# Softmax of the even head groups of a cross-attention: exp and sum by ScalarE straight from PSUM

## The chip, the cores and the metric

The program runs on all 8 cores of one Trainium2 chip. Each core computes its own 4 of the 32 batches; in the first stage every core also goes through all 32. The time is device microseconds of one execution, on the slowest core. The engines are called PE (TensorE, with PEld for its weight loads), DVE (VectorE), ACT (ScalarE), POOL (GpSimd) and SP (SyncE, which issues the DMAs).

## The reference, cut to what matters

The model has two layers, each an attention and a feed-forward part with residuals, on x of 32 x 128 x 1024. The change lies in the attention of the second layer:

```python
def _L1_xattn_ref(query, key, value, Wq, Wk, Wv, Wo):
    # DIM 1024, NUM_HEADS 32, NUM_KV_HEADS 8, HEAD_DIM 32
    q = (query @ Wq).reshape(b, sq, NUM_HEADS, HEAD_DIM).transpose(0, 2, 1, 3)
    k = (key @ Wk).reshape(b, sk, NUM_KV_HEADS, HEAD_DIM).transpose(0, 2, 1, 3)
    v = (value @ Wv).reshape(b, sk, NUM_KV_HEADS, HEAD_DIM).transpose(0, 2, 1, 3)
    k = jnp.repeat(k, rep, axis=1)
    v = jnp.repeat(v, rep, axis=1)
    scale = HEAD_DIM ** (-0.5)
    scores = jnp.einsum('bhqd,bhkd->bhqk', q, k) * scale
    probs = jax.nn.softmax(scores, axis=-1)
    out = jnp.einsum('bhqk,bhkd->bhqd', probs, v)
    out = out.transpose(0, 2, 1, 3).reshape(b, sq, DIM)
    return out @ Wo
```

Softmax goes over the 128 keys of one head. All is fp32; large products are made of three passes over high and low parts (`product`, L87 to L91).

## The kernel before, in words

**Three stages.** Stage one (`layer0_attention`, up to about 1080 us) is the first layer's attention. Stage two (`layer0_ffn_layer1_heads`, L884) makes for each of the core's 4 batches the first feed-forward part, and then the heads of the second attention. Stage three (`layer1_out_and_ffn`, L1702) is the output projection and the last feed-forward part. Between stages the semaphores are taken over anew, so stage three starts when every engine is through with stage two.

**Turns and steps.** In stage two `schedule` (L1029) gives each engine the same list of turns. In a turn five batches are under way at once: `before` (its last group), `i` (its softmax), `qk` (its q projection and its keys), `ffn` (its feed-forward part) and `first` (its layer norm and turn). Batch `i` = 0 to 3 is what this text calls turn 0 to 3; turns 2 and 3 have no `ffn`, and turn 3 no `qk`. A turn has 10 steps (STEPS, L1027), and in each step every engine issues its pieces in a written order. Nothing is planned by costs: an engine waits where the next piece of its list is not ready.

**The softmax of a batch.** The 32 heads are 8 groups of REP = 4 heads that share keys. A group g is one tile of 128 queries x 512 columns (4 heads x 128 keys).

- PE: `score(i, g)` (L1227) writes it to one of two PSUM banks, `score_bank[g % 2]`. Groups 0 and 1 come in step 0, group s + 1 in step s. A bank is free again when its reader has signalled: `s_less`, the subtraction.
- DVE: `less_max(i, g)` (L1630) takes each head's maximum out of PSUM (L1633) and subtracts it into `prob[:, g % 4]` in SBUF (L1639). Groups 0 and 1 in step 0, group s in step s.
- ACT: `exp_scores(i, g)` (L1417) makes exp in place, with the factor 32^-0.5 as its scale (L1419), in step g.
- DVE: `invert_sum(i, g)` (L1643), in step g + 1: the four sums (L1645) and their reciprocals (L1650).
- POOL: multiplies `prob` by the reciprocals (L1119).
- PE: `turn_probs(i, g)` (L1238, L1245) transposes it in step g + 3 to `turn_bank`; ACT's `copy_probT` (L1427) takes it to SBUF; four such groups are weighed with the values by `weigh_values` (L1248, L1259), and `copy_out` (L1432) brings the result to `o_sb`, which SP stores (L1076). The next `copy_out` first waits until the last store has landed.

**What else stands in the lists.** ACT, step 0: exp of group 0, then `copy_query` (L1338), `high_h2` (L1384, the high part of the normed x2, which the q projection needs), `copy_queryT`. ACT in the other steps: `tanh_z` (L1348) behind exp of group 2; `exp_picked` (L1352), `copy_q` (L1408) and `high_k` (L1401) in step 4, behind exp of group 4 and `copy_probT`; `copy_mix` (L1367) behind exp of group 6; in step 7 `copy_out`, exp of group 7, `copy_probT` of group 4, `high_qT` (L1414). In the steps 3, 4, 5 and 7 exp stands ahead of `copy_probT`, in the others behind it. DVE: `add_bu1` and `low_h2` (L1525) in step 0, `gelu` in 1, `learn` (L1577) in 2, `pick` in 3, `low_k` (L1540) in step 5 and after step 9, `gates` in 6, `add_ffn` (L1620, makes x2) and `low_qT` (L1532) in 8. PE: `make_q` (L1195) in steps 2 to 5, `up_values` (L1184) in 7.

**The weights of stage three.** In turn 3 SP waits until the last q projection is done (`q_ready`, L1066), and then issues eight DMAs of 1 MB each (L1069). The store of batch 2's output is issued behind them.

Of the kernel before, what the change touches and what calls it, by code (L numbers as in the profile page):

```python
# [19 lines left out]
ALU = mybir.AluOpType  # L20
ACT = mybir.ActivationFunctionType
AX = mybir.AxisListType

P = 128
# [5 lines left out]
HALF = 512  # L30
# [7 lines left out]
H1, KV1, D1 = 32, 8, 32  # L38
REP = H1 // KV1
# [844 lines left out]
def layer0_ffn_layer1_heads(nc, sems, w, ffn_weights, wide_weights, next_raw, next_loaded, keep, rows, x1_dram, kv_dram, x2_dram, o_dram):  # L884
# [6 lines left out]
    with ExitStack() as ctx:  # L891
# [6 lines left out]
        def signal(name, n):  # L898
            return Signal(sem(name), n)
# [13 lines left out]
        NG = KV1  # L913
# [98 lines left out]
        s_less = signal("s_less", NG)  # L1012
        s_exped = signal("s_exped", NG)
        s_summed = signal("s_summed", NG)
# [119 lines left out]
        def _(pe):  # L1134
# [92 lines left out]
            def score(i, g):  # L1227
                if g % 4 == 0:
                    need(pe, qT_low, i, g // 4 + 1)
                    need(pe, k_low, i, g // 4 + 1)  # L1230
                if g >= 2:
                    need(pe, s_less, i, g - 1)
                else:
                    need(pe, s_less, i.before(1), NG - 1 + g)
                product(nc, score_bank[g % 2][:, :], [m[:, g] for m in qT], [m[:, g] for m in k_diag],
                        True, True).then_inc(s_ready.sem, 1)
# [74 lines left out]
        def _(act):  # L1311
# [93 lines left out]
            def copy_q(i, half):  # L1405
                need(act, q_ready, i, half + 1)
                need(act, q_turned, i.before(1), 2)
                nc.scalar.copy(q[:, half * HALF:(half + 1) * HALF], q_bank[half][:, :]).then_inc(q_copied.sem, 1)  # L1408
# [8 lines left out]
            def exp_scores(i, g):  # L1417
                need(act, s_less, i, g + 1)
                nc.scalar.activation(prob[:, g % 4], prob[:, g % 4], ACT.Exp, scale=float(D1) ** -0.5).then_inc(s_exped.sem, 1)  # L1419
# [74 lines left out]
        def _(dve):  # L1494
# [135 lines left out]
            def less_max(i, g):  # L1630
                need(dve, s_ready, i, g + 1)
                sv = score_bank[g % 2][:, :].rearrange("p (r k) -> p r k", r=REP)
                nc.vector.tensor_reduce(s_max[g % 2][:, :], sv, AX.X, ALU.max).then_inc(s_maxed.sem, 1)  # L1633
# [3 lines left out]
                else:  # L1637
# [3 lines left out]
                                        ALU.subtract).then_inc(s_less.sem, 1)  # L1641

            def invert_sum(i, g):  # L1643
                need(dve, s_exped, i, g + 1)
                nc.vector.tensor_reduce(s_sum[g % 2][:, :], prob[:, g % 4].rearrange("p (r k) -> p r k", r=REP),  # L1645
                                        AX.X, ALU.add).then_inc(s_summed.sem, 1)
                need(dve, s_summed, i, g + 1)
# [410 lines left out]
```

## Time and profile before

| | us |
|---|---|
| Median of 3 runs | 1404.36 |
| All three runs | 1401.78, 1404.36, 1589.52 |
| The profiled execution, as timed | 1401.48 |
| Its span (first to last instruction, slowest core, core 4) | 1399.7 |
| Spans of its 8 cores | 1388.8 to 1399.7 |

The profile is of one execution on the slowest core. Its times count from the start of the span; 1.8 us of the timed execution lie outside it. A busy time is the sum of the engine's instructions; they overlap by some tenths of a us, so an instruction's row can be longer than the distance to the next one's start.

### The profile page before, as it was taken

To read this page: it belongs to the slowest core of one execution; us is meant where nothing else is said; L and a number is where in the kernel's file an instruction comes from. 1 tells how busy PE (TensorE), PEld (TensorE's weight loads), DVE (VectorE), ACT (ScalarE), POOL (GpSimd) and SP (SyncE) were. 2 spreads that over 40 slices of the span, in tenths; PEclk is the share of its full clock that TensorE was granted. 3 is DMA by queue.
4 is the path that set the end of the run, shared out by engine and by line. 5 is a ranking of instruction groups with operands and counts; after the bars stand their busy time and mean duration, and the time that the engine had idled before them with its cause. 6 is when DMAs were issued, how large, how long until landed. Compare 5 with 4: busy or idle time off the path is not lost. (4 is left out here: it accounts for less than half of the span.)

```text
span 1399.7 us, 19396 instructions; the slowest of 8 cores (1388.8 to 1399.7 us)
## 1 busy us (share of the span) xinstructions
PE 1284.0 (92%) x6442; PEld 957.8 (68%) x6442; DVE 1153.0 (82%) x1573; ACT 942.0 (67%) x1561; POOL 990.5 (71%) x771
## 2 busy tenths in 40 slices
PE   4899999999999999999999999999895588983898
PEld 2577777777777777777777777777674466651686
DVE  4899999999999999999999999999732678983612
ACT  4587787878878878787787878877642446654410
POOL 2589999899999999999999899998852213232210
PEclk9999999999999999999999999999996699996999
DMA  4766566655545565555455555547514201054020
GB/s 128 143 142 145 151 144 129 128 113 126 130 106 106 125 129 124 106 137 120 106 111 130 128 115 121 136 91 174 101 53 134 85 30 37 25 179 181 0 75 30
DMA packets 166183, 156.57 MB, mean 112 GB/s; under 512 B 11842, under 2 KB 145796, under 8 KB 164804
## 3 DMA queue, kind: packets, MB, share of 16 engines
q1 hardware_dynamic: 166084, 155.33, 46.6%
q8 instruction: 52, 0.85, 0.3%
q14 instruction: 47, 0.39, 0.1%
HBM read 78.74 MB, written 9.44 MB: 63 GB/s over the span
## 5 line engine op out<-in xcount | busy, mean ns | idle before, releaser
L435 POOL TENSOR_TENSOR a_q_T_lo<-a_q_T_raw,a_q_T_hi 128x512 fp32r<-128x512 f32 x256 | 328.9, 1285 | 60.9 <-ACT a_q_T_raw L675 60.9
L507 PE MATMUL a_qT_and_c<-a_k_expT,a_ctxT 128*128 128x512 f32 x512 | 266.8, 603 | 4.9 <-issue 4.2
L427 POOL TENSOR_TENSOR a_q_sm<-a_q_sm,a_q_inv 128x1024 f32<-128x1024 f32 x128 | 246.3, 1924 | 8.0 <-DVE a_q_inv L790 8.0
L674 ACT CAST a_q_T_hi<-a_qT_and_c 128x512 fp32r<-128x512 f32 x256 | 149.8, 585 | 99.1 <-PE a_qT_and_c L515 96.2
L660 ACT ACTIVATE a_k_exp<-a_k_bank,a_k_neg 128x1024 f32<-128x1024 f32 x126 | 141.2, 1121 | 46.7 <-DVE a_k_neg L766 46.6
L515 PEld LDWEIGHTS a_qT_and_c<-a_ident,a_q_sm 128*128 128x128 f32 x1024 | 125.6, 143 | 67.4 <-issue 59.0
L766 DVE TENSOR_REDUCE a_k_neg<-a_k_bank 128x1 f32<-128x1024 f32 x126 | 150.2, 1192 | 19.9 <-PE a_k_bank L91 19.9
L786 DVE TENSOR_REDUCE a_q_sum<-a_q_sm 128x16 f32<-128x1024 f32 x128 | 153.7, 1201 | 13.4 <-ACT a_q_sm L665 13.4
L780 DVE TENSOR_TENSOR a_q_sm<-a_q_wide,a_q_neg 128x1024 f32<-128x1024 f32 x128 | 156.7, 1224 | 4.4
L777 DVE TENSOR_REDUCE a_q_neg<-a_q_wide 128x16 f32<-128x1024 f32 x128 | 150.6, 1176 | 10.5 <-PE a_q_wide L91 10.5
L515 PE MATMUL a_qT_and_c<-a_ident,a_q_sm 128*128 128x128 f32 x1024 | 155.4, 274 | 2.0 <-ACT a_q_T_raw L675 2.0
L772 DVE STREAM_TRANSPOSE a_k_blocks<-a_k_exp 128x1024 f32<-128x1024 f32 x128 | 154.7, 1227 | 0.2
L89 PE MATMUL a_k_bank<-a_ctx_hi,a_wkT_hi 128*128 128x512 f32 x252 | 131.0, 520 | 24.1 <-ACT a_k_exp L660 13.1
L675 ACT COPY a_q_T_raw<-a_qT_and_c 128x512 f32<-128x512 f32 x256 | 152.5, 596 | 0.0
L665 ACT ACTIVATE a_q_sm<-a_q_sm 128x1024 f32<-128x1024 f32 x128 | 136.3, 1065 | 5.0 <-DVE a_q_sm L780 5.0
L89 PE MATMUL a_q_wide<-a_wqT_hi,a_xn_hl_hi 128*128 128x512 f32 x256 | 112.0, 438 | 0.7 <-DVE a_q_sm L780 0.7
L507 PEld LDWEIGHTS a_qT_and_c<-a_k_expT,a_ctxT 128*128 128x128 f32 x512 | 89.8, 191 | 24.3 <-issue 11.1
L90 PE MATMUL a_q_wide<-a_wqT_lo,a_xn_hl_hi 128*128 128x512 f32 x256 | 101.6, 397 | 0.0
L91 PE MATMUL a_q_wide<-a_wqT_hi,a_xn_hl_lo 128*128 128x512 f32 x256 | 101.3, 396 | 0.0
L91 PE MATMUL a_k_bank<-a_ctx_hi,a_wkT_lo 128*128 128x512 f32 x252 | 101.2, 402 | 0.0
L91 PE MATMUL a_o_bank<-a_q_T_hi,a_mix_hl_lo 128*128 128x512 f32 x256 | 100.7, 393 | 0.0
L90 PE MATMUL a_k_bank<-a_ctx_lo,a_wkT_hi 128*128 128x512 f32 x252 | 100.6, 399 | 0.0
(274 smaller groups left out, 2899.7 us busy)
## 6 DMA issues: line engine op xcount, KB each, us to landing
a_k_expT<-a_k_blocks SPq DMA_DIRECT2D x512, 128.0 KB, 3.2
a_ctx_raw<-in_ctx_dram SPq DMA_DIRECT2D x32, 512.0 KB, 7.7
a_x<-in_x_dram SPq DMA_DIRECT2D x32, 512.0 KB, 6.8
a_ctxT<-in_ctx_T_dram SPq DMA_DIRECT2D x32, 512.0 KB, 5.0
b_wq_raw<-in_L_xattn_Wq_dram SPq DMA_DIRECT2D x8, 512.0 KB, 11.4
wo_raw<-in_L_xattn_Wo_dram SPq DMA_DIRECT2D x4, 1024.0 KB, 11.2
sign_raw<-in_L_ffn_sign_dram SPq DMA_DIRECT2D x4, 1024.0 KB, 20.7
x_scratch<-a_o SPq DMA_DIRECT2D x4, 512.0 KB, 2.6
```

The source lines that it names most:

```text
L89: nc.tensor.matmul(out, lhs[0], rhs[0], start=first, stop=False)
L90: nc.tensor.matmul(out, lhs[0], rhs[1], start=False, stop=False)
L91: return nc.tensor.matmul(out, lhs[1], rhs[0], start=False, stop=last)
L427: nc.gpsimd.tensor_tensor(sm, sm, q_inv[n % 2][:, :].unsqueeze(2).to_broadcast([P, 2 * H0, D0]), ALU.mult).then_inc(q_normed, 1)
L435: nc.gpsimd.tensor_tensor(lo, raw, hi.bitcast(F32), ALU.subtract).then_inc(q_low, 1)
L507: nc.tensor.matmul(c_bank[:, :], ctxT[i % 2][:, m], k_expT[i % 2][:, m], start=(m == 0), stop=(m == KT - 1)).then_inc(c_step, 1)
L515: mm = nc.tensor.transpose(qT_bank[:, t * P:(t + 1) * P], q_sm[s // 2 % NPAIR][:, at:at + P], ident[:, :])
L675: nc.scalar.copy(raw, qT_bank[:, :]).then_inc(q_stored, 1)
L772: nc.vector.transpose(k_blocks[i % 2][:, :, t], k_exp[t % NKE][:, :].rearrange("p (b n) -> p b n", n=QUAD)).then_inc(k_turned, 1)
L777: nc.vector.tensor_reduce(q_neg[n % 2][:, :], qv, AX.X, ALU.max, negate=True).then_inc(q_maxed, 1)
L780: nc.vector.tensor_tensor(q_sm[n % NPAIR][:, :].rearrange("p (h d) -> p h d", d=D0), qv, q_neg[n % 2][:, :].unsqueeze(2).to_broadcast([P, ...
L786: nc.vector.tensor_reduce(q_sum[n % 2][:, :], q_sm[n % NPAIR][:, :].rearrange("p (h d) -> p h d", d=D0), AX.X, ALU.add).then_inc(q_summed, 1)
```

## The change

Groups with an even number (0, 2, 4, 6) go another way. DVE takes their maximum with its sign turned (`negate=True`) and nothing more. ACT then makes exp in four activations of 128x128, one for each head, straight from the score bank, with the negated maximum as bias (a [128, 1] pointer) and the sum of the head as accumulated output in `s_sum`; only the last of the four signals. So the subtraction (L1639) and the sum (L1645) of even groups go. Odd groups keep their way, with an addition of the negated maximum. The factor 32^-0.5 is taken to `copy_q` (L1408), and so lies in the scores already. The signals `s_less` and `s_summed` count the odd groups only. The score of an even group waits for exp of two groups before (and so the bank is held until then), the maximum of an even group waits for the same, and exp of an even group waits for its maximum, for the turn of the group that had its place in `prob`, and for the reciprocal two groups before.

```diff
-        s_less = signal("s_less", NG)
+        s_less = signal("s_less", NG // 2)
-        s_summed = signal("s_summed", NG)
+        s_summed = signal("s_summed", NG // 2)
...
-                if g >= 2:
-                    need(pe, s_less, i, g - 1)
+                if g % 2 == 0:
+                    need(pe, s_exped, i if g >= 2 else i.before(1), (g - 1) % NG)
                 else:
-                    need(pe, s_less, i.before(1), NG - 1 + g)
+                    need(pe, s_less, i if g >= 2 else i.before(1), (g - 1) // 2 if g >= 2 else NG // 2)
...
-                nc.scalar.copy(q[:, half * HALF:(half + 1) * HALF], q_bank[half][:, :]).then_inc(q_copied.sem, 1)
+                nc.scalar.mul(q[:, half * HALF:(half + 1) * HALF], q_bank[half][:, :], float(D1) ** -0.5).then_inc(q_copied.sem, 1)
...
             def exp_scores(i, g):
-                need(act, s_less, i, g + 1)
-                nc.scalar.activation(prob[:, g % 4], prob[:, g % 4], ACT.Exp, scale=float(D1) ** -0.5).then_inc(s_exped.sem, 1)
+                if g % 2:
+                    need(act, s_less, i, (g + 1) // 2)
+                    nc.scalar.activation(prob[:, g % 4], prob[:, g % 4], ACT.Exp).then_inc(s_exped.sem, 1)
+                    return
+                need(act, s_maxed, i, g + 1)
+                need(act, p_turned, i if g >= 4 else i.before(1), (g - 3) % NG)
+                need(act, s_inverted, i if g >= 2 else i.before(1), (g - 1) % NG)
+                for r in range(REP):
+                    part = slice(r * P, (r + 1) * P)
+                    op = nc.scalar.activation(prob[:, g % 4, part], score_bank[g % 2][:, part], ACT.Exp,
+                                              bias=s_max[g % 2][:, r:r + 1], accum_out=s_sum[g % 2][:, r:r + 1])
+                op.then_inc(s_exped.sem, 1)
...
             def less_max(i, g):
                 need(dve, s_ready, i, g + 1)
+                if g % 2 == 0:
+                    need(dve, s_exped, i if g >= 2 else i.before(1), (g - 1) % NG)
                 sv = score_bank[g % 2][:, :].rearrange("p (r k) -> p r k", r=REP)
-                nc.vector.tensor_reduce(s_max[g % 2][:, :], sv, AX.X, ALU.max).then_inc(s_maxed.sem, 1)
+                nc.vector.tensor_reduce(s_max[g % 2][:, :], sv, AX.X, ALU.max, negate=True).then_inc(s_maxed.sem, 1)
+                if g % 2 == 0:
+                    return
...
-                                        ALU.subtract).then_inc(s_less.sem, 1)
+                                        ALU.add).then_inc(s_less.sem, 1)
...
             def invert_sum(i, g):
                 need(dve, s_exped, i, g + 1)
-                nc.vector.tensor_reduce(s_sum[g % 2][:, :], prob[:, g % 4].rearrange("p (r k) -> p r k", r=REP),
-                                        AX.X, ALU.add).then_inc(s_summed.sem, 1)
-                need(dve, s_summed, i, g + 1)
+                if g % 2:
+                    nc.vector.tensor_reduce(s_sum[g % 2][:, :], prob[:, g % 4].rearrange("p (r k) -> p r k", r=REP),
+                                            AX.X, ALU.add).then_inc(s_summed.sem, 1)
+                    need(dve, s_summed, i, (g + 1) // 2)
```

## Rows read from the trace of the kernel before

**Rows 1.** The page: the span, and each engine's busy time, share and instructions.

```profile
span 1399.7 us, 19396 instructions; the slowest of 8 cores (1388.8 to 1399.7 us)
...
PE 1284.0 (92%) x6442; PEld 957.8 (68%) x6442; DVE 1153.0 (82%) x1573; ACT 942.0 (67%) x1561; POOL 990.5 (71%) x771
```

**Rows 2.** Windows, one a turn: start and end, length, busy time (instructions) of each engine.

```profile
core 4: us, PE busy (x) PEld busy (x) DVE busy (x) ACT busy (x) POOL busy (x), PEclk, DMA share, GB/s
1142.40:1182.70 40.30, 35.49 (x181) 26.72 (x181) 36.39 (x78) 22.44 (x46) 11.84 (x13) 0.96 0.04 14
1182.70:1220.10 37.40, 33.09 (x157) 23.36 (x157) 34.96 (x76) 21.76 (x44) 9.48 (x12) 0.91 0.10 36
1220.10:1251.50 31.40, 27.16 (x144) 20.72 (x144) 24.68 (x46) 19.38 (x35) 8.28 (x8) 0.95 0.39 127
1251.50:1283.50 32.00, 15.96 (x74) 7.77 (x74) 16.52 (x32) 10.73 (x19) 8.31 (x8) 0.79 0.55 197
```

**Rows 3.** Waits from 1138 to 1280: engine and line waited for, total, times, longest.

```profile
ACT b_prob L1419 <- DVE b_prob L1639: 40.6, 23, 4.4
...
PE b_turn L1245 <- ACT b_probT L1427: 15.9, 13, 5.4
```

**Rows 4.** Timelines of DVE and ACT, start of turn 1: start, length, instruction.

```profile
1182.74 0.69 DVE L1633 TENSOR_REDUCE b_s_max<-b_score 128x4 f32<-128x512 f32 x1
...
1185.73 1.28 DVE L1525 TENSOR_TENSOR b_hT_lo<-b_q,b_hT_hi 128x512 fp32r<-128x512 f32 x2
...
1184.19 0.63 ACT L1419 ACTIVATE b_prob<-b_prob 128x512 f32<-128x512 f32 x1 [0.95 <-DVE b_prob L1639]
1184.73 0.19 ACT L1338 COPY b_query<-b_wide 128x64 f32<-128x64 f32 x1
```

**Rows 5.** Timeline of DVE, the rest of turn 1; in brackets idle time before, and releaser.

```profile
1189.55 0.68 DVE L1633 TENSOR_REDUCE b_s_max<-b_score 128x4 f32<-128x512 f32 x1
...
1191.96 1.20 DVE L1577 SCALAR_TENSOR_TENSOR b_z<-b_zt,b_z 128x256 f32<-128x256 f32 x1 [0.20 <-ACT b_zt L1348]
...
1203.89 2.79 DVE L1540 TENSOR_TENSOR b_k_diag_lo<-b_out,b_k_diag_hi 32x512 fp32r<-32x512 f32 x4 [0.59 <-ACT b_k_diag_hi L1401]
...
1207.44 0.69 DVE L1639 TENSOR_TENSOR b_prob<-b_score,b_s_max 128x512 f32<-128x512 f32 x1
1208.05 0.67 DVE L1645 TENSOR_REDUCE b_s_sum<-b_prob 128x4 f32<-128x512 f32 x1
...
1212.31 0.66 DVE L1645 TENSOR_REDUCE b_s_sum<-b_prob 128x4 f32<-128x512 f32 x1
...
1213.57 1.28 DVE L1620 SCALAR_TENSOR_TENSOR b_x<-b_wide,b_gate,b_xh 128x1024 f32<-128x1024 f32 x1 [0.39 <-issue]
```

**Rows 6.** Timeline of PE, end of turn 1.

```profile
1212.87 1.08 PE L1245 MATMUL b_turn<-b_ident,b_prob 128*128 128x128 f32 x4 [1.90 <-ACT b_probT L1427]
```

**Rows 7.** Timeline of SP's queue, turns 2 and 3.

```profile
1239.05 3.21 SPq L1069 DMA_DIRECT2D wo_raw<-in_L_xattn_Wo_dram  x4
...
1254.07 0.33 SPq L1076 DMA_DIRECT2D o_scratch<-b_o  x1
```

**Rows 8.** Timeline of ACT, end of turn 3.

```profile
1270.65 0.58 ACT L1432 COPY b_o<-b_out 128x512 f32<-128x512 f32 x1 [4.93 <-DMA o_scratch<-b_o]
```

**Rows 9.** ACT, the nearest forms: one by line (stage one), then timelines of both stages.

```profile
L690 ACT ACTIVATE a_mix_hl_raw<-a_o_bank,a_k_inv 128x128 f32<-128x128 f32 x128 | 37.4, 400 | 0.0
...
503.79 1.17 ACT L690 ACTIVATE a_mix_hl_raw<-a_o_bank,a_k_inv 128x128 f32<-128x128 f32 x4
...
1200.55 0.51 ACT L1352 ACTIVATE b_picked<-b_picked,b_peak 128x256 f32<-128x256 f32 x1
1200.96 0.19 ACT L1352 ACTIVATION_READ_ACCUMULATOR b_picked<-b_picked,b_peak 128x1 f32 x1
1201.06 0.57 ACT L1408 COPY b_q<-b_q 128x512 f32<-128x512 f32 x1
```

**Rows 10.** Timeline of ACT, turn 1: exp of group 4.

```profile
1199.55 0.63 ACT L1419 ACTIVATE b_prob<-b_prob 128x512 f32<-128x512 f32 x1 [2.33 <-DVE b_prob L1639]
```

## The prediction

> **What bounds the kernel now.** Times are us from the start of the profiled execution unless said otherwise. The page comes first [rows 1]: PE is busy for 92% of the span and DVE for 82%, but that is a mean over three stages. The change touches only the second, some 140 us long. So the next view is the busy time in windows, one for each of its four turns (a turn is the stretch in which one batch goes through its softmax) [rows 2]. In turns 0 and 1 DVE is busy for 36.4 of 40.3 and 35.0 of 37.4 us, and PE for 35.5 and 33.1: two engines near their limit at once. In turn 2 both have a little room. In turn 3 DVE has 16.5 of 32.0 us and the DMA share is 0.55: something else ends that turn.
>
> The list of waits says who is late [rows 3]: exp waits for the subtraction 23 times, 40.6 us in total, and PE waits 15.9 us for the copies of the turned probabilities. That makes DVE the pacemaker of the group chain. But a wait of ACT is no loss in itself, so I looked at what PE does meanwhile in the timelines.
>
> - Start of a turn [rows 4]: DVE takes the maximum of group 0 at 1182.74, ACT's exp starts at 1184.19, and query's copy, on which the FFN branch hangs, is queued behind it at 1184.73.
> - Middle: PE runs its q projection, scores and turns nearly without a hole (33.1 of 37.4 us with the holes at both ends [rows 2]); a faster DVE gets no result out of it sooner.
> - End of a turn [rows 5, 6]: DVE reaches x2 (L1620) at 1213.57 and PE waits 1.90 us for a copy that stands behind the exp of group 7. This end is DVE's, and it starts the next turn. Turn 0 shows the same pattern some 40.4 us earlier.
> - Turn 3 [rows 7, 8]: SP issues 8 MB of weights at 1239.05, once the q projection of the last batch is done; the store of batch 2's output goes behind them at 1254.07, and ACT stands for 4.93 us until it has landed, at 1270.65. Behind that copy come exp of group 7, the rest of the stage and all of stage three.
>
> So the end is set by: when is the last q projection done (PE), plus the DMA time of 31.6 us (1270.65 less 1239.05), plus an unchanged tail. What the change gains in turn 3 ahead of 1270.65 only makes ACT's wait longer.
>
> **What is removed, added, moved.** Of 32 groups, 16 change.
>
> *DVE, removed for an even group:* the subtraction (0.69 long; the next row starts 0.61 later, 1207.44 to 1208.05 [rows 5]) and the sum, 0.67 long, which with its dependent reciprocal behind it holds DVE for 0.71. That is 1.32 us a group, 5.3 a turn, 21 in all. No gain can be more than 21.
>
> *ACT, added for an even group:* one exp of 128x512 out of SBUF (start to next start 0.54, 1184.19 to 1184.73 [rows 4]) becomes four of 128x128 out of PSUM with a pointer bias and an accumulator. No row shows just this. The nearest ones: four activations of 128x128 out of PSUM with a pointer scale take 1.17 together, one alone 0.40 (128 of them, 37.4 us busy), so (1.17 - 0.40) / 3 = 0.26 from start to start [rows 9]. The accumulator's read is its own instruction of 0.19, and the next starts 0.10 after it (1200.96 to 1201.06 [rows 9]). 4 x (0.26 + 0.10) = 1.44. From above, nothing overlapping: 4 x (0.40 + 0.19) = 2.36. From below, with the reads hidden: 1.04. I take 1.44, because both rows it is made of show the overlap: 0.90 more for a group, 14 us of ACT in all. The result is there 1.5 us after the start, against 0.63.
>
> The row for the pointer form is 0.26 from start to start. The Trainium skill ("ScalarE: Activation LUTs", What ACT_TABLE_LOAD costs) puts such an ACTIVATE at about 280 ns + 0.833 ns an element with about 93 ns of overlap, an estimate of 0.29 here. By that the group would cost 1.56 and each turn's start would slip 0.12 more, some 0.4 us over three turns. The row decides.
>
> The same page (Rules for kernel authors) sends max, add and multiply to VectorE, not to ScalarE, which speaks against moving the subtraction and sum. By the rows the pure exchange is 1.32 us off DVE for 0.90 on ACT, in turns where ACT is busy 22 of 40 us; the bias is a part of an exp that runs anyway.
>
> *Other edits:* the negated maximum and the addition in place of the subtraction have the shape of what they replace: 0, with 0.05 a group as the limit in either direction. The scale goes from exp into q's copy: eight copies of 128x512 that now carry a constant, 0 each, at most 0.1 (0.8 in all), beneath DVE's low part of k. SP, POOL and the DMAs issue the same things.
>
> *Waits:* PE's score of group g+2 now needs the whole exp of an even group g instead of its subtraction; queued behind that score are the turns, the q projection and all later PE work. ACT's exp now itself waits for the prob slot and for the reciprocal two groups back; both come in the order of DVE and PE well before, so 0.
>
> **The sum.** Turn 1, from its start, every step against the row of before:
>
> 1. Maximum 0 is done at 1183.42, exp 0 starts at 1183.45 and is passed at 1184.89, against 1184.73: query's copy is 0.16 late. DVE isn't; `low_h2` still starts by 1185.73 [rows 4].
> 2. Behind it the sum of group 0 is gone (0.70): with some 0.1 from `low_h2`, maximum 2 (1189.55 now) is 0.8 earlier, done at 1189.4. Exp 2 takes to 1190.9 and the tanh behind it 0.4, so `learn` starts at 1191.34 instead of 1191.96 [rows 5]: 0.62 earlier. The rest of that step's gain is idle time of DVE.
> 3. Sum 2 is gone (0.70): maximum 4 is 1.32 earlier. Exp 4 starts at 1197.5 instead of 1199.55 [rows 10] (its subtraction is gone too) and is passed at 1198.94 instead of 1200.09: 1.15 earlier. ACT's unbroken row of copies behind it (probabilities, picked exp, q, k's high part) brings this to k's low part, for which DVE waits: 1202.74 instead of 1203.89.
> 4. Subtraction 6 is gone (0.61): group 7's subtraction is 1.76 earlier, and so exp 7, the copy that PE stood for [rows 6], sum 7 and x2. That sum 6 is gone gives nothing, since sum 7 (1212.31) needs exp 7.
>
> So 1.76, and up to 2.0 if x2's 0.39 of idle time [rows 5] goes as well. With turn 0 the same: 3.6 for both. Of the 10.6 us taken off DVE in two turns, a third arrives.
>
> Turn 2 up to the last q projection: only the start counts, then PE runs through. Exp of group 0 is passed 0.16 later than now, and score 2 and h's high part wait for it: +0.2. The 4 us of DVE time saved there fall into its wait for k's high part, which is PE's.
>
> Turn 3: about 0.7 less for each pair of groups, hidden by the 4.93 us wait: 0. If that cover were gone, it would be up to 2.5 us of gain.
>
> Total: -3.6 + 0.2 = -3.4. The profiled execution took 1401.48 (its span 1399.7): 1398.1. The median of the runs shown, 1404.36, is 2.9 above that execution and the lowest run 0.3 above; I add the half, 1.5: **1399.6 us**.
>
> **Rivals.**
> *A. DVE's time comes off in full.* If the turns were DVE's from end to end, each would give 5.3: -10.6, so 1392.4. For it: 36.4 of 40.3 us busy. Against it: PE is as full, and DVE already waits for ACT at k's low part and at `learn`.
> *B. Nothing arrives.* PE's time fills the turns and a DVE that is early only waits: 0, so 1403.0. For it: PE's unbroken middle. Against it: PE's wait of 1.90 us at the end of turn 1, behind exp 7.
> *C. The first exp of a turn becomes the bound (slower).* Place: exp of group 0, with query's copy and h's high part queued behind it on ACT, and PE's q projection behind those. It decides from 1.28 us a group on (0.74 from 1183.45 to 1184.19, which the subtraction gives back, plus 0.54). At 2.36 each of three turns starts 1.1 later, and on ACT's lengthened list the ends have nothing to give: +3.3, so 1406.3. For it: no row shows this form; exp 0 waits 0.95 for DVE, with all of the next turn behind it. Against it: both rows show overlap.
>
> **How the numbers follow.** The forecast has 0.58, A 0.13, B 0.15, C 0.14. The range of 8 in 10 reaches towards A and to C's price: 1393.0 to 1406.3. The forecast's own range is 1397 to 1402, from the activation at 1.04 to 1.6. Two per cent, about what a measurement of this kernel can tell from no change, is 28 us. Faster than that would need more than the 21 us that DVE loses in all, slower more than twice ACT's 14 us on the path: 0.01 each, 0.98 within.
>
> **What would show it.** In the profile after: four b_prob activations and four reads for an even group, 1.3 to 1.6 us from the first start to the next instruction; DVE without 16 subtractions and 16 sums, but with new idle time at L1577 and L1540; the distance from turn 0's first maximum (where its window begins, 1142.40 [rows 2]) to the first weight DMA 3 to 4 us shorter than the 96.7 now; ACT's wait for the o_scratch store longer than 4.93, and 31 to 32 us between first weight DMA and its end; the tail behind it as now. The prediction is wrong if the weight DMAs don't come earlier (B or C), if they come 8 us or more earlier (A), or if stage one or three has moved.

## The result, and the profile after

| us | before | after |
|---|---|---|
| Median of 12 runs each | 1403.63 | 1397.42 |
| Lowest | 1399.48 | 1396.06 |
| Span of the profiled execution | 1399.7 (core 4) | 1396.2 (core 2) |
| Spans of its 8 cores | 1388.8 to 1399.7 | 1381.9 to 1396.2 |

The ratio is 0.9965, with a 95% interval of 0.9953 to 0.9977: 4.9 us less, between 3.2 and 6.6. It is not the quotient of the medians, since it leaves out the slow runs (1425.97, 1436.15 and 1589.52 before; 1529.81 after, where four cores had a granted clock of 0.85 to 0.88 and the others 0.96 to 0.97). The forecast was 1399.6, 3.4 us under a time before of 1403.0; it lies 2.2 us above what was measured, and its range of 1393.0 to 1406.3 holds it.

The page of the kernel after (core 2):

```profile
span 1396.2 us, 19492 instructions; the slowest of 8 cores (1381.9 to 1396.2 us)
...
PE 1279.6 (92%) x6442; PEld 955.2 (68%) x6442; DVE 1135.0 (81%) x1541; ACT 956.6 (69%) x1673; POOL 990.8 (71%) x771
```

Against [rows 1] DVE lost 18.0 us (1153.0 to 1135.0), ACT gained 14.6, and 4.9 arrived. Over the four turns below DVE lost 21.8, so the 21 of the prediction is there; in the other stages the two profiled cores differ by 3.8 the other way. The same turns as in [rows 2], by windows (start and end, length, busy time of PE, PEld, DVE, ACT, POOL, then granted clock, DMA share, GB/s):

```profile
core 2: us, PE busy (x) PEld busy (x) DVE busy (x) ACT busy (x) POOL busy (x), PEclk, DMA share, GB/s
1142.70:1180.50 37.80, 33.57 (x181) 25.47 (x181) 30.48 (x70) 26.30 (x74) 11.92 (x13) 1.00 0.04 15
1180.50:1215.50 35.00, 30.21 (x157) 21.43 (x157) 29.11 (x67) 25.38 (x73) 9.53 (x12) 1.00 0.10 38
1215.50:1247.60 32.10, 28.65 (x144) 21.63 (x144) 19.66 (x37) 22.96 (x63) 8.32 (x8) 0.90 0.38 124
1247.60:1276.80 29.20, 14.54 (x74) 7.58 (x74) 11.55 (x24) 14.19 (x47) 8.35 (x9) 0.82 0.55 215
```

Turns 0 and 1 are 37.8 and 35.0 us long; they were 40.3 and 37.4. In turn 1 DVE was busy for 94% and is for 83%; it has room now. The granted clock has moved too: from 0.96 and 0.91 to 1.00 in turns 0 and 1, and from 0.95 to 0.90 in turn 2. Both are looked at below.

ACT at the start of turn 1, and rows from its middle (start, length; in brackets the idle time before and what ended it):

```profile
1181.25 0.37 ACT L1427 ACTIVATE b_prob<-b_score,b_s_max 128x128 f32<-128x128 f32 x1 [0.23 <-DVE b_s_max L1645]
1181.51 0.19 ACT L1427 ACTIVATION_READ_ACCUMULATOR b_prob<-b_score,b_s_max 128x1 f32 x1
1181.61 0.36 ACT L1427 ACTIVATE b_prob<-b_score,b_s_max 128x128 f32<-128x128 f32 x1
...
1182.54 0.21 ACT L1427 ACTIVATION_READ_ACCUMULATOR b_prob<-b_score,b_s_max 128x1 f32 x1
1182.63 0.22 ACT L1338 COPY b_query<-b_wide 128x64 f32<-128x64 f32 x1
...
1194.43 0.37 ACT L1427 ACTIVATE b_prob<-b_score,b_s_max 128x128 f32<-128x128 f32 x1 [0.90 <-DVE b_s_max L1645]
...
1195.82 0.60 ACT L1437 COPY b_probT<-b_turn 128x512 f32<-128x512 f32 x1
...
1197.82 2.34 ACT L1401 CAST b_k_diag_hi<-b_out 32x512 fp32r<-32x512 f32 x4 [0.42 <-PE b_out L1223]
```

One head is an activation and a read, and the next head starts 0.36 later, then 0.34. Four take 1.38, from 1181.25 to 1182.63; 1.44 was predicted from two other rows. So query's copy starts 0.12 later than in [rows 4], in place of 0.16, counted from the turn's first maximum (1180.52 here, 1182.74 there).

DVE in the rest of turn 1, as in [rows 5]:

```profile
1189.04 0.43 DVE L1587 SCALAR_TENSOR_TENSOR b_z<-b_zt,b_z 128x256 f32<-128x256 f32 x1 [1.07 <-ACT b_zt L1348]
...
1193.70 0.69 DVE L1645 TENSOR_REDUCE b_s_max<-b_score 128x4 f32<-128x512 f32 x1
...
1200.20 2.79 DVE L1550 TENSOR_TENSOR b_k_diag_lo<-b_out,b_k_diag_hi 32x512 fp32r<-32x512 f32 x4 [2.73 <-ACT b_k_diag_hi L1401]
...
1206.60 0.69 DVE L1653 TENSOR_TENSOR b_prob<-b_score,b_s_max 128x512 f32<-128x512 f32 x1
...
1207.99 0.69 DVE L1660 TENSOR_REDUCE b_s_sum<-b_prob 128x4 f32<-128x512 f32 x1 [0.61 <-ACT b_prob L1420]
1208.71 0.18 DVE L1665 RECIPROCAL b_s_inv<-b_s_sum 128x4 f32<-128x4 f32 x1
1208.92 1.28 DVE L1630 SCALAR_TENSOR_TENSOR b_x<-b_wide,b_gate,b_xh 128x1024 f32<-128x1024 f32 x1
```

To see where the 2.4 us of a turn come from, count rows from that first maximum in both kernels (before: core 4, with [rows 5, 10] and the three rows here; after: core 2):

```profile
1198.11 0.68 DVE L1633 TENSOR_REDUCE b_s_max<-b_score 128x4 f32<-128x512 f32 x1
...
1210.89 0.69 DVE L1639 TENSOR_TENSOR b_prob<-b_score,b_s_max 128x512 f32<-128x512 f32 x1
...
1220.17 0.69 DVE L1633 TENSOR_REDUCE b_s_max<-b_score 128x4 f32<-128x512 f32 x1
```

| us after the turn's first maximum | before | after | less | predicted |
|---|---|---|---|---|
| `learn` starts | 9.22 | 8.52 | 0.70 | 0.62 |
| ACT starts exp of group 4 | 16.81 | 13.91 | 2.90 | 2.05 |
| ACT has passed exp of group 4 | 17.35 | 15.30 | 2.05 | 1.15 |
| `low_k` starts | 21.15 | 19.68 | 1.47 | 1.15 |
| subtraction (after: addition) of group 7 | 28.15 | 26.08 | 2.07 | 1.76 |
| x2 starts | 30.83 | 28.40 | 2.43 | 1.76, up to 2.0 |
| the next turn's first maximum | 37.43 | 35.00 | 2.43 | 1.76, up to 2.0 |

The steps are the predicted ones, two of them larger. Exp of group 4 starts 0.85 earlier than forecast. Most of this is `learn` itself, by its line in the kernel before and then in the one after (duration in ns: least, median, most):

```profile
L1577 DVE SCALAR_TENSOR_TENSOR b_z<-b_zt,b_z x4: 421/813/1202, 1091.8 to 1192.0; 128x256 f32<-128x256 f32 x4
```

```profile
L1587 DVE SCALAR_TENSOR_TENSOR b_z<-b_zt,b_z x4: 420/425/426, 1092.6 to 1189.0; 128x256 f32<-128x256 f32 x4
```

It took 1.20 in turns 0 and 1 before and takes 0.42 now, 0.78 less. DVE has no idle row between the start of `learn` and the maximum of group 4 in either kernel, so this arrives there in full: 6.15 us before (1191.96 to 1198.11) and 4.66 after (1189.04 to 1193.70), 1.49 less, of which 0.78 is `learn` and 0.70 the sum of group 2. What changed beside `learn` is POOL's multiplication, first before (core 4), then after (core 2):

```profile
1191.84 1.04 POOL L1119 TENSOR_TENSOR b_prob<-b_prob,b_s_inv 128x512 f32<-128x512 f32 x1 [2.82 <-DVE b_s_inv L1650]
```

```profile
1188.05 1.04 POOL L1119 TENSOR_TENSOR b_prob<-b_prob,b_s_inv 128x512 f32<-128x512 f32 x1 [2.10 <-DVE b_s_inv L1665]
```

Before, `learn` began at 1191.96 [rows 5], 0.12 after POOL, and lay beside it; now it begins at 1189.04, when POOL's row is all but over. Behind that ACT's list gives part back: high part of k waits 0.42 for PE (1197.82 above), a row that had no wait, and starts 2.00 after exp of group 4 is passed, where it was 1.43 (1200.09 to 1201.52). At x2 the 0.39 of idle time [rows 5] is gone.

At the end of turn 3, SP's queue and ACT's copy in the kernel after (core 2), as in [rows 7, 8]:

```profile
1235.75 3.20 SPq L1069 DMA_DIRECT2D wo_raw<-in_L_xattn_Wo_dram  x4
...
1250.32 23.57 SPq L1076 DMA_DIRECT2D o_scratch<-b_o  x2
```

```profile
1264.18 0.58 ACT L1442 COPY b_o<-b_out 128x512 f32<-128x512 f32 x1 [2.65 <-DMA o_scratch<-b_o]
```

From turn 0's first maximum (1142.70) to the first weight DMA are 93.05 us; they were 96.65. ACT's wait for the store is not longer than 4.93 but 2.65.

### The profile page after: what moved, and what is told of

It reads as the page before. It is cut to its first block and busy times, and to the rows that moved or that the text cites. A ratio compares the mean times of both kernels' runs of the same rounds, so it can differ in the third digit from the quotient of the medians.

```text
span 1396.2 us, 19492 instructions; the slowest of 8 cores (1381.9 to 1396.2 us)
## 1 busy us (share of the span) xinstructions
PE 1279.6 (92%) x6442; PEld 955.2 (68%) x6442; DVE 1135.0 (81%) x1541; ACT 956.6 (69%) x1673; POOL 990.8 (71%) x771
## 5 line engine op out<-in xcount | busy, mean ns | idle before, releaser
L660 ACT ACTIVATE a_k_exp<-a_k_bank,a_k_neg 128x1024 f32<-128x1024 f32 x126 | 141.3, 1121 | 42.2 <-DVE a_k_neg L766 42.2
## 6 DMA issues: line engine op xcount, KB each, us to landing
wo_raw<-in_L_xattn_Wo_dram SPq DMA_DIRECT2D x4, 1024.0 KB, 10.6
```

## One core is not eight: the three stretches on all cores

The rows so far are of one core. The same stretches were read on all eight, in both kernels and in all experiments. "Last stretch" is from turn 2's first maximum to the first weight DMA, T0 to W the whole from turn 0's first maximum to that DMA (us).

| kernel | turn 0 | turn 1 | last stretch | T0 to W |
|---|---|---|---|---|
| before | 40.4 (one 41.2) | 37.45 | 18.85 on 5 cores, 20.4 on 3 | 96.7 to 98.3, mean 97.4 |
| after | 37.83 | 35.02 | 20.2 to 20.5 | 93.05 to 93.4 |
| e0_after | 37.83 | 35.01 | 20.2 to 20.5 | 93.1 to 93.3 |
| e5_pe_kept_busy | 37.83 | 35.01 | 19.04 | 91.8 to 92.0 |
| e6_two_o | 37.83 | 35.02 | 20.2 to 20.5 | 93.1 to 93.4 |
| e7_both | 37.83 | 35.02 | 19.04 | 91.9 |
| e1_g0_via_dve | 38.67 | 35.47 | 19.5 on 6, 20.4 on 2 | 93.7, 94.6 |
| e2_only_g6 | 39.7 (two 40.3) | 36.5 to 36.7 | 18.85 on 4, 20.4 on 4 | 95.2 to 97.2 |
| e3_only_g0 | 39.6 to 40.4 | 36.25 to 36.5 | 19.03 (one 20.5) | 95.3 to 96.3 |
| e4_all_via_act | 42.2 to 42.4 | 36.2 (one 39.9) | 21.2 (one 22.6) | 99.5 to 103.5 |
| e8_scale_moved_only | 40.4 (two 41.2) | 37.44 | 18.86 | 96.7 (two 97.5) |
| e9_three_more_exps | 40.35 (two 41.2) | 36.7 to 37.4 | 20.4 to 20.7 (one 21.7) | 97.5 to 98.7 |
| e10_dve_sums_too | 38.8 (two 39.6) | 35.6 (two 36.6) | 19.5 to 20.5 | 93.9 to 96.7 |
| e11_before_with_both | 40.4 (two 41.2) | 37.45 | 18.85 on 5, others 19.4, 20.7, 20.7 | 96.7 to 98.5, mean 97.4 |

The spread within a line of this table goes largely with the granted clock, read on every core in windows of 3 us, and of 0.5 us where it fell. In e2 and e3 turn 0 is 39.7 and 39.6 on the cores where the clock stays at 1.00 throughout it (six and one), and 40.0 to 40.4 on the others, where it falls near the end of the turn. In e10 the two cores with 39.5 and 39.6, and then 36.6, are the two where it falls at 28.5 us and again at 42.

Is a part of the gain in turns 0 and 1 the higher clock in the windows above? The rows say no. Before, the clock falls in turn 0 on all eight cores: on seven 31.5 to 32.0 us after the first maximum, behind the start of x2 (30.7), on core 6 at 29.8, and x2 starts at 30.7 there too. After it starts at 28.1, so the whole gain is there before the clock falls. From x2 to the next turn's first maximum are 9.71 us on the seven cores and 9.72 after; on core 6 they are 10.51, and that is its 41.2. In turn 1 these are 6.60 us on all eight cores before and after, and turn 1 before is 37.45 both on cores 1, 4 and 6, where the clock falls inside it, and on the five where it does not. Core 4's half clock is shown further below; core 0 at the same place:

```profile
1211.00:1214.00 3.00, 1.74 (x13) 1.32 (x13) 2.57 (x5) 2.98 (x7) 1.95 (x2) 1.00 0.01 3
1214.00:1217.00 3.00, 2.22 (x10) 1.42 (x10) 2.94 (x7) 1.41 (x3) 0.83 (x3) 1.00 0.44 175
```

So the two turns gave 2.57 and 2.43, together 5.0, where 3.6 was forecast. The last stretch grew by 1.4 to 1.6 against the five cores of before, where +0.2 was forecast. One miss of 1.4 and one of 1.2 the other way: between the profiled cores the sum is -3.6, forecast -3.4. Over all eight cores it is -4.2 in the mean (97.4 to 93.2), since three cores had the long last stretch before.

## The experiments

### Where the last stretch lost 1.4

My theory after the result: TensorE's clock. Windows of 3 us (columns as above) around the start of turn 2, for the kernel before (core 4), after (core 2), and e5 below (core 1):

```profile
1213.00:1216.00 3.00, 3.00 (x13) 2.61 (x14) 2.61 (x5) 2.43 (x5) 1.51 (x2) 0.50 0.12 45
1216.00:1219.00 3.00, 3.00 (x10) 2.15 (x9) 2.93 (x8) 1.79 (x5) 1.12 (x4) 0.54 0.33 132
1219.00:1222.00 3.00, 1.85 (x17) 1.02 (x16) 2.92 (x5) 2.05 (x3) 0.00 (x0) 1.00 0.00 0
```

```profile
1212.00:1215.00 3.00, 1.15 (x7) 0.50 (x5) 2.92 (x7) 1.37 (x3) 1.12 (x4) 1.00 0.12 48
1215.00:1218.00 3.00, 2.40 (x12) 1.77 (x16) 2.47 (x4) 2.77 (x11) 0.00 (x0) 0.53 0.00 0
1218.00:1221.00 3.00, 3.00 (x17) 1.64 (x10) 2.36 (x5) 2.10 (x5) 1.04 (x1) 0.90 0.27 49
```

```profile
1210.30:1213.30 3.00, 2.67 (x14) 1.82 (x12) 2.92 (x7) 1.37 (x3) 1.12 (x4) 1.00 0.08 30
1213.30:1216.30 3.00, 2.60 (x19) 1.30 (x18) 2.38 (x4) 2.78 (x11) 0.00 (x0) 1.00 0.00 0
1216.30:1219.30 3.00, 3.00 (x14) 2.42 (x14) 2.79 (x7) 2.49 (x9) 1.04 (x1) 1.00 0.71 235
```

The kernel before has it on a core with the long last stretch too (core 2, same view):

```profile
1214.00:1217.00 3.00, 3.00 (x13) 1.72 (x6) 2.93 (x7) 2.34 (x5) 0.00 (x0) 0.50 0.24 76
```

0.50 is the lower of the two levels, 1.2 GHz. In the kernel before, on core 4, it lay at 1213 to 1219, behind the 1.90 us that PE stood for a copy [rows 6], and the clock was whole again before `turn_h2`'s transposes. In the kernel after PE is idle later, for 2.13 us ahead of those transposes, and runs them at half clock (PE's timeline, core 2):

```profile
1215.60 1.97 PE L1191 MATMUL b_q<-b_ident,b_h 128*128 128x128 f32 x8 [2.13 <-ACT b_h L1376]
1217.50 1.58 PE L1259 MATMUL b_out<-b_probT,b_kv 128*32 128x512 f32 x8
```

Eight transposes take 1.97, and the products behind them 1.58; at full clock they are 1.09 and 1.06 (e5 below). They lie ahead of the high part of the normed x2 and so of the q projection. On all eight cores of the kernel before, a last stretch of 18.85 goes with a clock that fell earlier (cores 1, 4, 6) or not at all (0, 3), and 20.4 with one that fell behind the start of turn 2 (2, 5, 7). After, it falls within 1.5 us of that start on all eight.

**e5_pe_kept_busy** puts eight products of a resident weight into the `wide` bank, which nobody reads in turn 2, ahead of these transposes. (This and the products in e7 and e11, the extra activations in e9 and the extra sums in e10 are dead work: their results are used nowhere.)

```diff
+                    if qk is not None and ffn is None and s == 0:
+                        for _ in range(8):
+                            nc.tensor.matmul(wide[:, 0:HALF], wq[0][:, 0, 0:P], wq[0][:, 0, 0:HALF], start=True, stop=True)
                     if qk is not None:
                         if s == 0:
                             turn_h2(qk)
```

> Eight products of 128x512 into the idle bank wide go ahead of turn 2's (the only turn with qk and no ffn) transposes, in PE's 2.1 us of waiting for h. Theory (clock): the last stretch is 1.4 us longer after the change because PE idles before turn 2 and its granted clock is at the half for the next 3 us, in which it is on the path; with the products the clock stays at 1.0 and the last stretch is 18.9 to 19.1, turns 0 and 1 as in the changed kernel, the time 1.4 us less. Rival (exp of group 0 is what delays turn 2): the stretch stays at 20.3, or grows by what the products overrun, up to 0.5.

**e0_after**, the kernel after unchanged, ran beside it for comparison.

> The changed kernel once more, on the chip of the three runs beside it. Three stretches of stage two are compared throughout: turn 0 and turn 1 (from one turn's maximum of group 0 to the next's), and the last stretch, from turn 2's maximum of group 0 to the first weight DMA. The profiles in hand give 40.4, 37.45 and 18.85 (20.4 on three of eight cores) before, and 37.8, 35.0 and 20.2 to 20.5 after. Expected again: 37.8, 35.0, 20.3, and 0.9965 times the kernel before.

PE of e5 (core 1), the products and the same transposes:

```profile
1211.44 2.09 PE L1294 MATMUL b_wide<-wide_weights 128*128 128x512 f32 x8
1213.82 1.09 PE L1191 MATMUL b_q<-b_ident,b_h 128*128 128x128 f32 x8 [0.28 <-ACT b_h L1379]
1214.84 1.06 PE L1259 MATMUL b_out<-b_probT,b_kv 128*32 128x512 f32 x8
```

The granted clock stays at 1.00 on all eight cores, from turn 0 to the first weight DMA, the transposes take 1.09, and the last stretch is 19.04 on all of them in place of 20.2 to 20.5, within what was expected. So the clock is shown to be the cause of all but 0.19 of the loss, and 0.19 fits the late exp of group 0 that was predicted as +0.2. In the time the expected 1.4 us can't be told: e5 0.9969 [0.9954, 0.9984] against before, e0 0.9977 [0.9963, 0.9990] (1397.57 and 1397.88).

### Where the end of turn 3 stands

**e6_two_o** gives `copy_out` a second buffer, so that it doesn't wait for the last store; **e7_both** is e5 and e6 together.

```diff
-        o_sb = sb("o", [P, 2, HALF])
+        o_sb = [sb(f"o{p}", [P, 2, HALF]) for p in range(2)]
...
-                need(act, o_out, i.before(1), 1)
-                nc.scalar.copy(o_sb[:, n], out_bank[:, :]).then_inc(o_copied.sem, 1)
+                need(act, o_out, i.before(2), 1)
+                nc.scalar.copy(o_sb[i.odd][:, n], out_bank[:, :]).then_inc(o_copied.sem, 1)
```

> Two o_sb buffers, so that copy_out of batch 3 no longer waits for the store of batch 2's output. Theory (the last weight DMAs and the store behind them set the end of stage two): ACT's wait of 0.8 to 5.6 us for the store goes and stage three begins some 2 to 5 us earlier on those cores; the three stretches stay at 37.8, 35.0 and 20.3. Rival (stage three is held by the weights anyway, or the contention for DMA goes into its loads): stage three begins earlier but ends within 1 us of the changed kernel.

> Both edits. If the two are independent the gains add: 1.4 us from the products and 2 to 5 us from the buffer, so 3 to 6 us under the changed kernel. If the weights' arrival is the next bound, the buffer's part shrinks and the sum is some 2 us.

Before, ACT's wait for the store was 4.9 us on core 4, 1.6 to 3.5 on five cores and none on two, where ACT waited 1.3 for PE instead; after, none on one core and 0.9 to 5.6 on the others; in e6 and e7 there is none. From the first weight DMA to that copy pass 27.9 to 31.6 us before, 26.9 to 31.4 after, 26.2 to 28.0 in e6. Stage three begins 2.1 us earlier in the mean than in e0 (its first DMA is 131.9 after T0, against 134.0), the low end of what was expected, and 1.3 of that is gone again by the end (118.8 against 117.5 from there). Times: e6 1396.02, ratio 0.9959 [0.9942, 0.9976]; e7 1394.17, 0.9945 [0.9930, 0.9959]. By its median e7 is the best version found (e0 ran beside it: 1397.88, 0.9977 [0.9963, 0.9990]); the two intervals don't touch. It is 3.7 us under e0, inside the 3 to 6 expected.

**e11_before_with_both** asks whether e7's gain is the products' and the buffer's own: both put into the kernel before.

> The kernel before the change, with the eight products and the second o_sb of e7 and nothing of the softmax change. It measures what the change is worth once the clock and the store no longer cover anything: e7 runs with turns of 37.8 and 35.0 and a last stretch of 19.04. Theory (the change gains 2.6 and 2.4 us in turns 0 and 1, and its loss in turn 2 was the clock's alone): turns 40.4 and 37.45, last stretch 18.85 on all eight cores, so T0 to the first weight DMA 96.7 against e7's 91.9, 4.8 us; the time 0.998 to 0.999 of the kernel before. Rival (e7's gain is the products' and the buffer's own): its time is within 1 us of e7's.

1401.29 against 1404.00, ratio 0.9987 [0.9978, 0.9997]. So they are worth 0.13% in the kernel before, and 0.32% on top of the change (0.9945 against 0.9977). The change is worth 0.23% in e0's runs, 0.35% in the result, and 0.42% with both in place (0.9945 against 0.9987, each against the kernel before beside it); with intervals of 0.1% and more on each, only the order is sure. T0 to W is 97.4 in the mean in e11 and 91.9 in e7, 5.5 us. From W to ACT's copy are 28.0 to 28.2 us in e11 and 26.2 to 28.0 in e7: up to 1.8 that the change gains in turn 3 once no store covers it, where "up to 2.5" was forecast. One part of the expectation missed: the last stretch was to be 18.85 on all eight cores, and was 20.7 on two and 19.4 on a third. The half clock still reaches into turn 2 on the two cores with 20.7, ends just ahead of it on the third, and lies earlier in turn 1 on two more. The products prevent the half clock in the kernel after, not on every core of this one.

### Which group gives what

The same code, with the set of groups that go through ACT as the only thing changed (after: 0, 2, 4, 6).

```diff
+        VIA_ACT = (2, 4, 6)     # e1; e2: (6,); e3: (0,); e4: all eight; e8: none
+        VIA_DVE = [g for g in range(NG) if g not in VIA_ACT]
...
-                if g % 2:
-                    need(act, s_less, i, (g + 1) // 2)
+                if g in VIA_DVE:
+                    need(act, s_less, i, VIA_DVE.index(g) + 1)
```

> Groups 2, 4 and 6 go through ACT, group 0 as before. Compared by the three stretches (changed kernel 37.8, 35.0, 20.3; before 40.4, 37.45, 18.85 or 20.4). Theory (the prediction's step 1 is a small loss, sum 0 a gain that is lost again at the wait for tanh): turns 0 and 1 within 0.3 of the changed kernel. The last stretch stays at 20.3 if it is the clock, and goes back to 18.9 if exp of group 0 delays it.

> Only group 6 goes through ACT. The prediction's step 4 alone: its subtraction is off DVE ahead of group 7, which is 0.6 us in each of turns 0 and 1: 39.8 and 36.85. Rival: the whole gain sits there, since PE fills the middle: 38 and 35.2. If nothing arrives, 40.4 and 37.45.

> Only group 0 goes through ACT. By the prediction the start slips 0.1 and the sum of group 0 is off DVE: 0.7 us at most of gain in turns 0 and 1 if DVE is the pace there, 0 if the rest of the turn takes it up. I expect 39.6 to 40.4 and 36.8 to 37.45. The last stretch tells whether exp of group 0 by itself gives the 1.5 us (then 20.3) or not (then 18.85 or 20.4 as the clock falls).

> All groups as before the change, but with the factor moved to q's copy, the negated maximum and the addition. By the prediction these cost nothing: turns 0 and 1 at 40.4 and 37.45, last stretch 18.85 or 20.4, within 0.2.

- e8 has the scale in q's copy, the negated maximum and the addition, and no group through ACT: 40.4, 37.44 and 18.86, the lengths of before (1402.94, before 1403.18, one run each). The edits put down at 0 cost 0.
- e2, group 6 alone, takes 0.7 off turn 0 and 0.75 to 0.95 off turn 1. Step 4 of the prediction said 0.61. On two cores turn 0 gained only 0.1, with the half clock in it.
- e3, group 0 alone, takes 1.0 to 1.2 off turn 1, where 0.65 was expected at the most: a miss. Off turn 0 it takes 0.8 on the one core without the half clock, and nothing to 0.4 on the others. Its last stretch is 19.03 on seven cores, 0.18 over before: the late first exp by itself.
- e1, all but group 0, is 0.84 and 0.46 longer than after. I had expected 0.3 at the most: a miss. Group 0's missing sum does carry through to the end of the turn, as step 2 had it.

One run each: e1 1399.69, e2 1399.09, e3 1400.25, with before at 1400.18. Single times are too coarse for these; the stretches decide.

### The other way round: more on ACT, less off DVE

**e4_all_via_act** sends all eight groups through ACT.

> All eight groups go through ACT. DVE loses twice as much (2.6 us per pair of groups), ACT gains 0.84 for each odd group. If DVE's time is what a turn is made of, turns 0 and 1 shrink by another 2.5. By the path's theory the end of a turn hangs on exp 7, which becomes 0.84 longer while its subtraction (0.61 to 0.72) goes, and ACT's list grows by 3.4: turns 0 and 1 within 0.8 of the changed kernel (37 to 38.6 and 34.2 to 35.8).

Turn 0 became 42.2, longer than before, where 37 to 38.6 was expected: a miss. Turn 1 became 36.2, where 34.2 to 35.8 was expected: over the range, but 1.2 shorter than before. The time is 1406.77 against 1400.18, one run each. Its waits in turn 0 (core 1: engine and line that waited, for what; total, times, longest):

```profile
DVE b_k_diag_lo L1553 <- ACT b_k_diag_hi L1404: 5.3, 1, 5.3
...
PEld b_score L89 <- ACT b_prob L1430: 2.2, 2, 1.9
...
ACT b_k_diag_hi L1404 <- PE b_out L1225: 1.7, 1, 1.7
PE b_score L89 <- ACT b_prob L1430: 1.5, 1, 1.5
```

With no group left to DVE, each bank is held until ACT has passed its exp, and PE's next score waits for ACT. But that is so in turn 1 as well, where DVE waits the same 5.3 us for k's high part. What sets the turns apart is the granted clock. The same nine us of turn 0 and turn 1 on core 1, then of turn 1 on core 4:

```profile
1146.00:1155.00 9.00, 7.18 (x17) 4.70 (x18) 6.64 (x20) 5.60 (x29) 3.04 (x3) 0.65 0.01 3
1188.40:1197.40 9.00, 7.49 (x33) 4.71 (x34) 6.67 (x20) 6.19 (x30) 3.07 (x3) 1.00 0.26 88
```

```profile
1186.50:1195.50 9.00, 8.14 (x21) 4.18 (x22) 6.64 (x20) 6.20 (x30) 3.03 (x3) 0.55 0.28 88
```

In turn 0 the clock falls on all eight cores in this stretch (on core 1 from 4.6 to 11.5 us after the first maximum, behind the 1.48 us that PE stood for the exp that held its bank). In turn 1 it falls there on core 4 alone, for 10 us, and that core's turn is 39.9 where the other seven have 36.2: the half clock goes with 3.7 us. Turn 0 is 2.8 to 3.6 us longer than turn 1 in the other kernels, on cores whose clock doesn't fall ahead of x2, so without it e4's turn 0 would be some 39 to 40 (an estimate, from 36.2): under before's 40.4, and still over what was expected. By this it is the half clock that made turn 0 longer than before. The last stretch of 21.2, without half clock on six cores, is 2.2 over e5's 19.04; that part I put down to the held banks and ACT's longer list, which were not told apart. All this is read from the cores of one execution; no run kept PE busy here.

**e9_three_more_exps** keeps the change and adds three activations of 128x128 to each even group, 0.78 us.

```diff
                 for r in range(REP):
...
+                for r in range(3):
+                    op = nc.scalar.activation(spare[:, r], score_bank[g % 2][:, 0:P], ACT.Exp, bias=s_max[g % 2][:, 0:1])
```

> The changed kernel, with three more exps of 128x128 (0.25 to 0.26 us each) behind the four of an even group: a group costs ACT 2.15 instead of 1.38, near the dear end of the range. Rival C of the prediction: each turn's start slips 0.77, and the ends have nothing left to give, so turns 0 and 1 return to 40 and 37.2. Path theory: exp 0 (0.77), the tanh behind exp 2 (0.77) and the copies behind exp 4 (0.77) are links of one chain; the turns grow by 1 to 2.3 each, to 39 to 40 and 36 to 37.3. If ACT has room: they stay at 37.8 and 35.0.

**e10_dve_sums_too** keeps the change and lets DVE also sum even groups, 0.67 each.

```diff
+                else:
+                    nc.vector.tensor_reduce(spare[:, :], prob[:, g % 4].rearrange("p (r k) -> p r k", r=REP),
+                                            AX.X, ALU.add)
```

> The changed kernel, but DVE also sums the even groups into a spare tile that nobody reads: 0.6 to 0.7 us of DVE for each, 2.6 a turn, with ACT and all waits as changed. If DVE's time is what counts (rival A), turns 0 and 1 grow by 2.6 each, to 40.4 and 37.6. By the path's steps 0.6 of sum 2 and nothing of sums 0, 4 and 6 is on the path once DVE waits: they grow by 0.5 to 1.3.

In e10 some 2.7 us a turn back on DVE cost 1.0 and 0.6 on six cores, inside what was expected: DVE's time is felt to a third or a quarter. (On the two cores with the half clock it cost 1.7 to 1.8 and 1.6.) That is against rival A. In e9 some 3.1 us a turn more on ACT cost 2.5 and 1.7 or more: four fifths and half of it are felt. Turn 0 came out at rival C's figure, over the 39 to 40 of the path's theory, and turn 1 within the theory's. T0 to W is 97.5 to 98.7, no shorter than before; the time, 1405.27 with before at 1403.18, is one run each. ACT is the dearer engine here, as rival C had it; the kernel after is quicker because its activations are cheap, 1.38 a group, where C's price was 2.36 (e9's is 1.38 + 0.78 = 2.16). But e9 does not lose at the first exp of a turn alone, as C said. Counted from turn 0's first maximum (e9 core 1, after core 2), query's copy starts 0.76 later (2.86 for 2.10), `learn` 1.56 (10.08 for 8.52), k's high part 2.15 (19.06 for 16.91) and x2 2.58 (30.68 for 28.10): exp of groups 0, 2 and 4 adds 0.76, 0.80 and 0.59 to the chain.

## Why the prediction was right, and where it missed

- *What bounds:* right in the main. The end of a turn is DVE's and gains, and of what DVE lost under a third arrives (e10 shows much the same ratio backwards). That the middle is PE's shows only in the wait of k's high part; the middle gained more than forecast (step 3 below).
- *ACT's price:* 1.44 a group, measured 1.38. The Trainium skill ("ScalarE: Activation LUTs", What ACT_TABLE_LOAD costs) led to an estimate of 0.29 an activation and so 1.56 a group; by the rows above an activation takes 0.25 to 0.26 up to its read. The row from the kernel before was the better source. The Trainium skill's rule in the same page (Rules for kernel authors), to use VectorE and not ScalarE for max, add and multiply, would have kept the subtraction and the sum on DVE. For every second group the move gained 0.35% here; for all groups (e4) the time was longer, with the half clock in it.
- *Turns 0 and 1, -3.6:* mis-sized, measured -5.0 (2.57 and 2.43). Steps 1, 2 and 4 were right within 0.1 (0.12 for 0.16, 0.70 for 0.62, 0.60 for 0.61). Step 3 failed: it gave exp of group 4 only the missing sum, with `learn` at its old 1.20. It takes 0.42, so ACT passed exp 2.05 earlier. The same step took ACT's row of copies behind it as unbroken; k's high part waited for PE, which took 0.57 of the 2.05, and k's low part came 1.47 earlier, not 1.15. And x2's idle time of 0.39, left as "up to 2.0", went as well (0.36). 0.32 + 0.36 is what turn 1 gave more (2.43 less 1.76). Turn 0 gave 0.14 more still. There k's high part has no such wait for PE as in turn 1, and the low part came 1.86 earlier; the rest was not followed up.
- *Last stretch, +0.2:* the 0.2 is there (e3, e5: 0.19), and on top of it 1.2 to 1.5 of half clock, which was not in the sum at all: "then PE runs through" left out that its clock could fall. Three of the eight cores of the kernel before already had it; I had read one that hadn't.
- *Turn 3, hidden by ACT's 4.93 us:* right in kind on six cores, wrong in size. 4.93 was the wait of one core; the others had 3.5 or less, and two didn't wait for the store at all. After W another 0.5 us came off in the mean (T0 to stage three's first DMA 139.0 before, 134.3 after, of which 4.2 before W), but e8, with the turns of before, has 137.6, so 0.5 can't be told from scatter.
- *The signs named:* DVE's idle time at `learn` and `low_k` came (1.07 and 2.73 above), as did a T0 to W 3 to 4 us shorter (3.6 between the profiled cores). "ACT's wait longer than 4.93" and "31 to 32 us" to its end did not, except on one core (5.59 and 31.37).
- *Tail:* from stage three's first DMA to the end 116.2 to 118.0 us before, and 116.2 to 119.9 after, 1.2 more in the mean. It looks like scatter: e8 and e11, with the turns of before, have 117.7 and 117.8 in the mean, e0 117.5 and e7 117.5, and the kernel after 118.1 to before's 116.9. No run was made for it.
- *Rivals:* A fell by e10, B by the table of stretches, C by the price of 1.38. That lies a little over the 1.28 from which C was to decide, and the start of a turn did slip, by 0.12; e9 shows that an ACT dearer by 0.78 a group turns the result round, and that it does so along the whole chain, not at the first exp.

That the sum came out at -3.6 for -3.4 was luck: two errors, 1.4 and 1.2 us, had opposite signs.

## What to carry to other kernels

Where two engines share a chain, find at which points the engine that is to be relieved is late, and count only what arrives there: here 5 us in two turns, where 10.6 were taken off. Moving work between them pays while the receiving engine's price stays under the slack it had; take that price from overlapping rows, start to start. Read more than the profiled core before a stretch or a wait goes into a sum, and look at the granted clock of the stretch on each.

## What the runs showed of the hardware

**Two rows that lay beside each other.** `learn` is a 128x256 operation of DVE with two inputs, and POOL's multiplication a 128x512 one. In turns 0 and 1 of all fourteen profiles, on all eight cores, there is no exception: where `learn` begins 0.11 to 0.13 after POOL (before, e2, e3, e8, e11) it takes 1.20, and where it begins 0.98 to 1.01 after (after, e0, e1, e5, e6, e7, e10) or 1.7 to 1.8 after (e4, e9) it takes 0.42 to 0.43. The slow one ends at 1193.16, 0.28 after POOL's row (1192.88), as if it had stood until POOL was nearly through. The Trainium skill ("SBUF — State Buffer", SBUF: two separate sides) says that VectorE and GpSimd share one pair of ports, which an operation of VectorE with two inputs in SBUF (against one of GpSimd that reads SBUF) or one of GpSimd holds for its whole length while the other stands. The rows agree, but for 0.14 us: 0.42 from POOL's end would be 1193.30. No run moved POOL's row alone, so the port as the cause is argued, not shown.

**The clock after an idle PE.** On core 2 of the kernel after, PE stood for 2.13 us and then ran at 0.53 of its clock for 3 us on the path, which on the eight cores cost 1.2 to 1.5 us (20.2 to 20.5 against 19.04 in e5). On cores 1, 4 and 6 of the kernel before the half clock came earlier, at the end of turn 1, and cost nothing there or in the last stretch (37.45 and 18.85, as on cores 0 and 3, which had none). The idle time alone doesn't decide: on all eight cores of before PE stood for 1.9 us at the end of turn 1, and five kept 1.00 behind it; cores 0 and 3 also stood for 2.48 ahead of turn 2's transposes and kept it. In the kernel after a gain upstream moved the half clock onto the path, in e4 it fell into the q projection and went with 3.7 us of a turn.
